# Early attention runs spread over the convolution's slots, and expert rows finished inside the tile loop

## The chip, the cores and the metric

The kernel runs on 1 core of one Trainium2 chip. Times are device microseconds (us) of one execution, from the first to the last thing that the core does. Engines are named as in the profile: PE (TensorE), PEld (its weight loads), DVE (VectorE), ACT (ScalarE), POOL (GpSimd), SP (SyncE); a name with q is the engine's queue.

## What is computed

64 clips of 4000 samples go through seven strided convolutions, each followed by a layer norm over the 128 channels and a gelu; 12 tokens a clip are left. They are projected to 192 features, pass one attention block (6 heads over the 12 tokens of a clip) and one feed-forward block in which each of the 768 tokens uses expert 0 ("common") and the one of 9 experts that its router likes best ("sel").

```
for w, g, b, s in zip(conv_ws, ln_gs, ln_bs, strides):      # 7 layers
    h = gelu(layernorm(conv1d(h, w, s)) * g + b)
h = layernorm(h) @ proj_w + proj_b                           # (64, 12, 192)
h = h + attention(layernorm(h))
x = layernorm(h)
p, routes = max, argmax of softmax(x @ Ws + bs)              # 9 experts
out = expert e: gelu(x @ W1[e] + b1[e]) @ W2[e] + b2[e]
final = common if routes == 0 else p * sel + (1 - p) * common
return h + final
```

## The kernel before

**Convolution.** The work is cut into two passes of 32 clips and 214 groups (layer, up to four time steps). `arranged()` simulates the engines with a small cost model (`Clock`) and writes down an order of 229 slots (`SLOTS`); a slot holds one group or nothing. Every engine walks the slots in that order. In a slot PE convolves its group (line 690 for layer 0, 712 for layers 1 to 4, 700 for layers 5 and 6) and then transposes the group of three slots before (line 723, `LAG` = 3); ACT squares (1277) and applies gelu to the group of three slots before (1297); DVE sums the squares (1025) and normalises the group of the slot before (1031); POOL takes the power -1/2 (547). Layer 0's last group stands in slot 200.

**Early runs.** The tokens are handled in 8 runs of 96. Pass 0's four runs are done while pass 1 is still being convolved. A run has 32 steps (`STEPS`): transposes and matmuls on PE, statistics and copies on DVE, copies and the softmax's exponential on ACT, two-instruction powers on POOL. `STEPS_AT[k]` says which steps every engine appends to its slot k. All steps of a run wait for one another by semaphores; each engine takes them in the order of the slots, so an engine that waits for a step holds back everything behind it. Before, one step goes into each slot up to slot 200 and from there on 2.6 in the mean:

```
credit += 1.0
if credit >= (PACE if free < L0_DONE else PACE_LATE):   # 1.0, 2.6
    credit = 0.0
    free += 1
```

Worked through, this puts run 0 into slots 139 to 170, run 1 into 171 to 200, run 2 into 201 to 211, and run 3 into 211 to 222. The PE steps of a run are `turn_h`, `turn_norm_h`, `project`, `turn_1`, `qkv`, `scores`, `turn_probs`, `values`, `turn_heads`, `out_project`, `turn_2`, `logits`. Behind the slots come the four late runs of pass 1, side by side, with expert 0's work between them.

**Routing and tiles.** Tokens are sorted by expert into rows of `sorted_tokens` in DRAM, each with its own number (column 192); rows that no token fills hold numbers of 768 and over. 13 tiles of 128 rows are then handled: PE transposes a tile (`turn_tile`, 920), multiplies it up (`up`, 930 and 931) and down (`down`, 941), always `turn` of the next tile first; DVE copies the transposed tile (`take`, 1223 and 1224) and adds the bias of the second layer (`result`, 1231); ACT applies gelu (`hidden`, 1391); SP loads the expert's weights and the tile's rows; POOL scatters the result to `chosen_results` by number (644). DVE's order is take 0, take 1, take 2, result 0, take 3, result 1, shares, the sum with expert 0 (`acc`, eight instructions of line 1244), take 4, result 2, and so on. PE may transpose a tile only when the one before is taken.

**End.** When all scatters have landed, SP loads `chosen_results` back in token order (522), DVE adds them times the share p to `acc` (1259), and SP stores `acc` to the output (526).

Of the kernel before, what the change touches and what calls it, by code (L numbers as in the profile page):

```python
# [5 lines left out]
F32 = mybir.dt.float32  # L6
I32 = mybir.dt.int32
F32R = mybir.dt.float32r
ALU = mybir.AluOpType
# [115 lines left out]
def arranged():  # L125


    left = {k: list(v) for k, v in EVERY.items()}
    at, slots, clock = {}, [], Clock()
# [24 lines left out]
    return slots + [None] * LAG  # L154


SLOTS = arranged()
# [35 lines left out]
PACE, PACE_LATE = 1.0, 2.6  # L193
PART = 4
L0_DONE = AT[EVERY[NPASS - 1, 0][-1]]

STEPS_AT = [[] for _ in range(NS)]
free = AT[EVERY[0, 6][-1]] + LAG + 1
credit = 0.0
for r in range(RUNS_A_PASS):  # L200
    for step in STEPS:
        STEPS_AT[free].append((step, r))
        credit += 1.0
        if credit >= (PACE if free < L0_DONE else PACE_LATE):
            credit = 0.0
            free += 1
assert free < NS, free

# [41 lines left out]
def audio_tower(nc, a, out):  # L250
    ctx = ExitStack()
    with ctx:
# [50 lines left out]
        sel = kept  # L303
# [7 lines left out]
        acc = sb("acc", [M, NT, D])  # L311
# [62 lines left out]
        ys_dram = nc.dram_tensor("chosen_results", [TOKENS + P, D], F32, kind="Internal").ap()  # L374
# [67 lines left out]
        s_got = [sem(f"results_here{i}") for i in range(0, NT, 2)]  # L442
        s_fin = sem("sum_done")
# [16 lines left out]
        def _(sp):  # L460
# [60 lines left out]
            for i in range(0, NT, 2):  # L521
                sp.dma_start(sel[:, i:i + 2, :], ys_dram[i * M:(i + 2) * M, :].rearrange("(i p) d -> p i d", p=M)).then_inc(s_got[i // 2], 16)

            for i in range(0, NT, 2):
                sp.wait_ge(s_fin, i + 2)
                sp.dma_start(out.rearrange("(i b) t d -> (b t) i d", i=NT)[:, i:i + 2, :], acc[:, i:i + 2, :]).then_inc(s_out, 16)
            sp.wait_ge(s_out, 16 * NT // 2)
# [3 lines left out]
        def _(gp):  # L531
# [42 lines left out]
            for k, g in enumerate(SLOTS):  # L574
# [29 lines left out]
                if k == 28:  # L604
                    gp.dma_start(ys_dram[0:TOKENS, :].rearrange("(j p) d -> p j d", p=P),
                                 zero[:, 0:D].unsqueeze(1).to_broadcast([P, TOKENS // P, D])).then_inc(s_cleared, 16)
# [26 lines left out]
            gp.wait_ge(s_cleared, 32)  # L633
# [5 lines left out]
            gp.wait_ge(s_numbers, 16)  # L639
            for j in range(NTILE):  # L640
# [3 lines left out]
                gp.indirect_dma_start(out=ys_dram[:, :], out_offset=bass.IndirectOffsetOnAxis(ap=numbers[:, j:j + 1].bitcast(mybir.dt.uint32), axis=0),  # L644
                                      in_=ysb[:, j % 2, :], in_offset=None).then_inc(s_ys[j % 2], 16)
# [327 lines left out]
        def _(ve):  # L973
# [76 lines left out]
            def tokens(step, r):  # L1050
# [3 lines left out]
                x1 = acc[:, r, :]  # L1054
# [171 lines left out]
            def result(j, half, b, first=False):  # L1226
                own = ve.value_load(owni[0:1, bass.ds(j, 1)], min_val=0, max_val=NE - 1)
                ve.wait_ge(e_down, j + 1)
                if not first:
                    ve.wait_ge(s_ys[b], 16 * half)  # L1230
                nc.vector.tensor_tensor(ysb[:, b, :], ps[:, 4 + b, 0:D], b2s[:, bass.ds(own * D, D)], ALU.add).then_inc(e_res, 1)  # L1231
# [4 lines left out]
            take(1, 1, True)  # L1236
            take(2, 0)
# [3 lines left out]
            shares()  # L1241
            for i in range(NT):
                ve.wait_ge(c_kept, i + 1)
                nc.vector.scalar_tensor_tensor(out=acc[:, i, :], in0=kept[:, i, :], scalar=c0[:, i:i + 1],
                                               in1=acc[:, i, :], op0=ALU.mult, op1=ALU.add).then_inc(c_acc, 1)
# [10 lines left out]
            ve.wait_ge(c_acc, NT)  # L1256
            for i in range(NT):
                ve.wait_ge(s_got[i // 2], 16)
                nc.vector.scalar_tensor_tensor(out=acc[:, i, :], in0=sel[:, i, :], scalar=r8[:, 3, i:i + 1],
                                               in1=acc[:, i, :], op0=ALU.mult, op1=ALU.add).then_inc(s_fin, 1)  # L1260
# [3 lines left out]
        def _(ac):  # L1264
# [159 lines left out]
```

## Time and profile before

| | us |
|---|---|
| median of 3 runs | 742.27 (742.12 to 754.79) |
| the profiled execution, its own time | 743.43 |
| its span, first to last instruction | 741.7 |
| convolution alone, up to slot 139 | 0 to 296 |
| convolution with the early runs | 296 to 575 |
| late runs, expert 0, routing | 575 to 671 |
| tiles | 671 to 730 |
| end | 730 to 741.7 |

The profiled execution stands 1.2 us above the median; 1.7 us of its time lie outside the span. PE is busy for 629.7 us of the span (85%), DVE for 362.0, ACT for 321.5, POOL for 274.2. "PEclk" is the clock that PE was granted, as a share of 2.4 GHz: 1.0 is full speed, 0.5 is the lower level of 1.2 GHz. A time in a chain or timeline is counted from the span's start.

### The profile page before, as it was taken

How to read it: one execution, taken by the hardware profiler on the slowest of the kernel's cores; microseconds unless marked ns; L12 is line 12 of the kernel's file. 1: busy time of each engine (PE TensorE's matmuls, PEld its weight loads, DVE VectorE, ACT ScalarE, POOL GpSimd, SP SyncE). 2: the span in 40 equal slices, each digit the busy share in tenths (PEclk: the TensorE clock that was granted, in tenths of full speed). 3: DMA queues.
4: the chain of work that ended last, by engine and by line, in shares of the span. 5: the costliest groups of instructions: out<-in, count | busy, mean ns of one | idle time of the engine just before them, and what ended most of it. 6: DMA issues, size and time to landing. Idle time of an engine off the chain costs nothing.

```text
span 741.7 us, 11372 instructions
## 1 busy us (share of the span) xinstructions
PE 629.7 (85%) x3917; PEld 537.5 (72%) x3918; DVE 362.0 (49%) x748; ACT 321.5 (43%) x584; POOL 274.2 (37%) x364
## 2 busy tenths in 40 slices
PE   5688999999899999978889887766676997999993
PEld 4577888889789888867788676645554547679993
DVE  5846566566555655655556455333222445513112
ACT  3446665666655666545465355323222221221110
POOL 3446665555545555543455234311101300141121
PEclk9989999999999999999999989977655696799998
DMA  3302311111100000000000000000000100045542
GB/s 86 81 28 88 78 59 39 33 33 33 32 2 2 1 1 1 1 1 0 1 2 2 0 1 1 1 0 0 1 0 1 48 0 1 1 113 162 159 140 80
DMA packets 19557, 24.35 MB, mean 33 GB/s; under 512 B 3736, under 2 KB 15492, under 8 KB 19506
## 3 DMA queue, kind: packets, MB, share of 16 engines
q1 hardware_dynamic: 17890, 19.92, 9.3%
q0 software_dynamic: 1456, 3.75, 1.7%
q8 instruction: 31, 0.51, 0.3%
q14 instruction: 20, 0.16, 0.1%
q10 hardware_dynamic: 160, 0.01, 0.0%
HBM read 19.34 MB, written 4.34 MB: 32 GB/s over the span
## 4 chain that ended last, share of the span: by engine, by line
PE 70%; DVE 11%; ACT 8%; issue 7%; DMA 2%; SPq 1%; POOL 1%; DVEq 0%; ACTq 0%; POOLq 0%
PE ps L712 37%; PE ps L723 7%; ACT sq L1277 4%; DVE xh L1031 4%; PE ps L941 3%; ACT hall L1297 2%; PE ps L854 2%; PE ps L930 2%; PE ps L931 2%; PE ps L810 2%; PE ps L847 2%; PE ps L848 2%; DVE ssum L1025 1%; DMA W2s<-in_L_tok_conv_w_dram 1%; PE ps L700 1%
## 5 line engine op out<-in xcount | busy, mean ns | idle before, releaser
L547 POOL TENSOR_TENSOR rstd<-ssum,neghalf 128x4 f32<-128x4 f32 (+3 forms) x214 | 209.9, 982 | 313.0 <-DVE ssum L1025 312.4
L712 PE MATMUL ps<-wt,hall 128*128 128x128 f32 (+1 forms) x1724 | 288.5, 325 | 7.1 <-ACT hall L1297 6.2
L712 PEld LDWEIGHTS ps<-wt,hall 128*128 128x128 f32 x1724 | 261.0, 203 | 29.1 <-DVE xh L1031 5.9
L1025 DVE TENSOR_REDUCE ssum<-sq 128x4 f32<-128x516 f32 (+3 forms) x214 | 141.0, 659 | 228.8 <-ACT sq L1277 228.5
L1277 ACT ACTIVATE sq<-ps 128x512 f32<-128x512 f32 (+3 forms) x214 | 123.8, 579 | 242.3 <-PE ps L712 221.4
L1297 ACT ACTIVATE hall<-ps,lncol 128x512 f32<-128x512 f32 (+2 forms) x208 | 159.8, 768 | 15.2 <-PE ps L723 14.9
L723 PE MATMUL ps<-ident,xh 128*128 128x128 f32 x814 | 128.8, 279 | 25.3 <-DVE xh L1031 23.3
L1031 DVE TENSOR_TENSOR xh<-ps,rstd 128x512 f32<-128x512 f32 (+3 forms) x214 | 140.7, 658 | 5.2 <-POOL rstd L547 4.0
L723 PEld LDWEIGHTS ps<-ident,xh 128*128 128x128 f32 x814 | 97.5, 143 | 42.9 <-DVE xh L1031 36.6
L690 PE MATMUL ps<-w0t,xT 100*128 100x512 f32 x104 | 51.1, 493 | 0.6 <-DVE w0t L1018 0.6
L1391 ACT ACTIVATE hall<-ps 128x768 f32<-128x768 f32 x13 | 10.5, 811 | 57.1 <-PE ps L931 57.1
L644 POOL DMA_INDIRECT chosen_results<-hall,numbers x13 | 12.5, 961 | 60.2 <-DVE hall L1231 58.1
L930 PE MATMUL ps<-hall,spare 128*128 128x128 f32 x156 | 30.2, 275 | 0.0
L931 PE MATMUL ps<-xstb,spare 65*128 65x128 f32 x156 | 30.2, 274 | 0.0
L553 POOL TENSOR_TENSOR veps<-mv,eps 96x1 f32<-96x1 f32 x24 | 4.5, 188 | 66.9 <-DVE mv L1043 66.6
L1231 DVE TENSOR_TENSOR hall<-ps,wt 128x192 f32<-128x192 f32 x13 | 4.6, 356 | 47.0 <-PE ps L941 47.0
L941 PE MATMUL ps<-W2s,hall 128*128 x156 | 27.3, 326 | 0.0
L941 PEld LDWEIGHTS ps<-W2s,hall 128*128 128x128 f32 x156 | 25.1, 190 | 0.0
L930 PEld LDWEIGHTS ps<-hall,spare 128*128 128x128 f32 x156 | 23.7, 191 | 0.1
L931 PEld LDWEIGHTS ps<-xstb,spare 65*128 65x128 f32 x156 | 23.6, 191 | 0.0
L661 PE MATMUL ps<-ident,x 128*100 128x128 f32 x104 | 16.6, 287 | 6.4 <-ACT hall L1297 3.8
L690 PEld LDWEIGHTS ps<-w0t,xT 100*128 100x128 f32 x104 | 20.4, 196 | 1.3 <-DVE w0t L1018 0.7
(226 smaller groups left out, 527.3 us busy)
## 6 DMA issues: line engine op xcount, KB each, us to landing
W2s<-in_L_ffn_W_dram SPq DMA_DIRECT2D x9, 576.0 KB, 4.1
spare<-in_L_ffn_W_dram SPq DMA_DIRECT2D x13, 384.0 KB
spare<-in_L_ffn_W_dram SPq DMA_DIRECT2D x13, 192.0 KB
sorted_tokens<-zero POOLq DMA_DIRECT2D x1, 1254.5 KB, 9.4
hall<-sorted_tokens SPq DMA_DIRECT2D x13, 96.0 KB, 2.3
wt<-in_L_ffn_b_dram SPq DMA_DIRECT2D x1, 864.0 KB, 4.3
W2s<-in_L_tok_conv_w_dram SPq DMA_DIRECT2D x4, 192.0 KB, 3.8
chosen_results<-zero POOLq DMA_DIRECT2D x1, 576.0 KB, 4.0
```

Source lines behind the costliest of these rows:

```text
L547: gp.tensor_tensor(rstd[:, n % YBUF, 0:count], ssum[:, n % YBUF, 0:count], neghalf[:, 0:count], ALU.pow).then_inc(rstd_done, 1)
L661: last = nc.tensor.transpose(tr[m % TRBUF][0:4 * SPAN, j * P:(j + 1) * P], src, ident[:, :])
L690: nc.tensor.matmul(o[:, 0:count * C], xT[:, v % XTR, t0 // STEP[0] % UNIT, :], w0t[:, 0:count * C], start=True, stop=True).then_inc(conv_d ...
L712: last = nc.tensor.matmul(o[:, lo * C:hi * C], h[l - 1][:, (base + i) % RING[l - 1], :], wt[:, taps, :].rearrange("p t c -> p (t c)"), sta ...
L723: last = nc.tensor.transpose(tr[m % TRBUF][:, j * P:(j + 1) * P], xh[:, n % XHBUF, j * C:(j + 1) * C], ident[:, :])
L930: nc.tensor.matmul(o, W1r[:, b, f * P:(f + 1) * P], xst[:, b, :], start=True, stop=False)
L931: last = nc.tensor.matmul(o, W1rb[:, b, f * P:(f + 1) * P], xstb[:, b, :], start=False, stop=True)
L941: last = nc.tensor.matmul(o, ht[:, b, f * P:(f + 1) * P], W2s[:, bass.ds(own, 1), f, :].rearrange("p e d -> p (e d)"), start=(f == 0), sto ...
L1025: nc.vector.reduce_sum(ssum[:, n % YBUF, 0:count], sq[:, n % SQBUF, 0:count, :], axis=X).then_inc(ssum_done, 1)
L1031: nc.vector.tensor_tensor(xh[:, n % XHBUF, 0:count * C].rearrange("p (j c) -> p j c", c=C), ps[:, bank(n), 0:count * C].rearrange("p (j c) ...
L1277: nc.scalar.activation(sq[:, n % SQBUF, 0:count, 0:C], ps[:, bank(n), 0:count * C].rearrange("p (j c) -> p j c", c=C), ACT.Square)\
L1297: nc.scalar.activation(dst, src, ACT.Gelu, bias=lncol[:, 8 + l:9 + l], scale=lncol[:, l:l + 1])\
```

## The change

There are two edits, independent of each other.

1. `arranged()` also returns the planner's PE time at the end of each slot (`ENDS`). The steps of the four early runs are placed by it: the 48 PE steps get due times at equal distances from the first free slot to the last, and each goes into the first slot that is due, at least one slot behind the one before. `norm_h`, `norm_1`, `norm_2` and `exp` open a slot of their own; all other steps share the slot of the PE step ahead of them. Worked through, run 0 gets slots 139 to 158, run 1 160 to 180, run 2 182 to 202, run 3 203 to 224.
2. `shares` and the sum with expert 0 are moved on DVE ahead of take 2. ACT then stores `acc` twice: with the share as a 193rd column to `sums_and_shares` in DRAM, and without it to the output. POOL waits for both stores, and then fetches for each tile, by number, its tokens' sums and shares into `rest` (two buffers, two tiles ahead). DVE's `result` becomes two instructions: rest = bias * share + rest, then ysb = psum * share + rest. POOL scatters these finished rows into the output; numbers of 768 and over are dropped by the bounds check, in both directions. The reload, the last sums, the last stores, and the early clearing of `chosen_results` are gone.

```diff
+        ends.append(clock.pe)
+    for _ in range(LAG):
+        slots.append(None)
+        clock.take(None)
+        ends.append(clock.pe)
+    return slots, ends
...
+begun, spread, count = ENDS[now - 1], ENDS[-1] - ENDS[now - 1], 0
+for r in range(RUNS_A_PASS):
+    for q, step in enumerate(STEPS):
+        if step in TURN_STEPS:
+            due = begun + spread * count / (len(TURN_STEPS) * RUNS_A_PASS)
+            count += 1
+            now = min([k for k in range(now + (count > 1), NS) if ENDS[k] >= due] + [NS - 1])
+        elif step in WAITING:
+            now = min(now + 1, NS - 1)
+        STEPS_AT[now].append((step, r))
...
             for b in range(2):
                 sp.wait_ge(s_ys[b], 16 * ((NTILE - b + 1) // 2))
-            for i in range(0, NT, 2):
-                sp.dma_start(sel[:, i:i + 2, :], ys_dram[i * M:(i + 2) * M, :] ...
-            for i in range(0, NT, 2):
-                sp.wait_ge(s_fin, i + 2)
-                sp.dma_start(out ..., acc[:, i:i + 2, :]).then_inc(s_out, 16)
+            sp.wait_ge(s_out, 16)
...
+            gp.wait_ge(s_kept_acc, 16)
+            gp.wait_ge(s_out, 16)
+            def fetch(j):
+                gp.indirect_dma_start(out=rest[:, j % 2, :], out_offset=None, in_=acc_dram[:, :], in_offset=place(j),
+                                      bounds_check=TOKENS - 1, oob_is_err=False).then_inc(s_rest[j % 2], 16)
+            fetch(0)
+            fetch(1)
             for j in range(NTILE):
                 gp.wait_ge(e_res, j + 1)
                 if j >= 1:
                     gp.wait_ge(s_ys[(j - 1) % 2], 16 * ((j - 1) // 2 + 1))
+                gp.indirect_dma_start(out=out.rearrange("b t d -> (b t) d"), out_offset=place(j), in_=ysb[:, j % 2, :], ...
+                if j + 2 < NTILE:
+                    fetch(j + 2)
...
             def result(j, half, b, first=False):
+                ve.wait_ge(s_rest[b], 16 * (half + 1))
+                nc.vector.scalar_tensor_tensor(out=rest[:, b, 0:D], in0=b2s[...], scalar=rest[:, b, D:D + 1],
+                                               in1=rest[:, b, 0:D], op0=ALU.mult, op1=ALU.add).then_inc(s_biased, 1)
+                ve.wait_ge(s_biased, j + 1)
                 ve.wait_ge(e_down, j + 1)
-                nc.vector.tensor_tensor(ysb[:, b, :], ps[:, 4 + b, 0:D], b2s[...], ALU.add).then_inc(e_res, 1)
+                nc.vector.scalar_tensor_tensor(out=ysb[:, b, :], in0=ps[:, 4 + b, 0:D], scalar=rest[:, b, D:D + 1],
+                                               in1=rest[:, b, 0:D], op0=ALU.mult, op1=ALU.add).then_inc(e_res, 1)
...
             take(1, 1, True)
+            shares()
+            for i in range(NT):
+                ...  acc[:, i, 0:D] = kept[:, i, :] * c0[:, i] + acc[:, i, 0:D]
+            nc.vector.tensor_copy(acc[:, :, D], r8[:, 3, :]).then_inc(c_acc, 1)
             take(2, 0)
             result(0, 0, 0, True)
...
             hidden(1, 1, True)
+            ac.wait_ge(c_acc, 1)
+            ac.dma_start(acc_dram.rearrange("(i p) d -> p i d", p=M), acc[:, :, :]).then_inc(s_kept_acc, 16)
+            ac.dma_start(out.rearrange("(i b) t d -> (b t) i d", i=NT), acc[:, :, 0:D]).then_inc(s_out, 16)
```

## Rows read from the trace of the kernel before

**Rows 1.** The page's granted PE clock, in 40 equal slices of the span.

```profile
PEclk9989999999999999999999989977655696799998
```

**Rows 2.** Stretches: length, each engine's busy time (instructions), PE clock, DMA share, GB/s.

```profile
60.00:296.00 236.00, 220.31 (x1557) 199.75 (x1557) 142.34 (x236) 145.87 (x251) 130.86 (x161) 1.00 0.11 31
296.00:472.00 176.00, 151.60 (x979) 131.83 (x979) 96.04 (x182) 89.52 (x163) 74.03 (x92) 0.94 0.00 1
472.00:575.00 103.00, 70.23 (x316) 53.12 (x314) 30.69 (x77) 26.66 (x57) 14.97 (x23) 0.68 0.00 1
```

**Rows 3.** Squares and layer-0 matmuls by line: 60 to 296, then 296 to 472.

```profile
L1277 ACT ACTIVATE sq<-ps 128x512 f32<-128x512 f32 (+3 forms) x118 | 68.6, 581 | 89.4 <-PE ps L712 89.4
L690 PE MATMUL ps<-w0t,xT 100*128 100x512 f32 (+1 forms) x58 | 27.7, 479 | 0.0
...
L1277 ACT ACTIVATE sq<-ps 128x512 f32<-128x512 f32 x64 | 37.6, 588 | 85.6 <-PE ps L712 80.3 <-PE ps L690 4.5 <-PE ps L700 0.7
L690 PE MATMUL ps<-w0t,xT 100*128 100x512 f32 (+1 forms) x31 | 14.7, 478 | 0.0
```

**Rows 4.** The page's costliest groups: busy us, mean ns of one | idle before.

```profile
L547 POOL TENSOR_TENSOR rstd<-ssum,neghalf 128x4 f32<-128x4 f32 (+3 forms) x214 | 209.9, 982 | 313.0 <-DVE ssum L1025 312.4
L1025 DVE TENSOR_REDUCE ssum<-sq 128x4 f32<-128x516 f32 (+3 forms) x214 | 141.0, 659 | 228.8 <-ACT sq L1277 228.5
L1277 ACT ACTIVATE sq<-ps 128x512 f32<-128x512 f32 (+3 forms) x214 | 123.8, 579 | 242.3 <-PE ps L712 221.4
L1297 ACT ACTIVATE hall<-ps,lncol 128x512 f32<-128x512 f32 (+2 forms) x208 | 159.8, 768 | 15.2 <-PE ps L723 14.9
L1031 DVE TENSOR_TENSOR xh<-ps,rstd 128x512 f32<-128x512 f32 (+3 forms) x214 | 140.7, 658 | 5.2 <-POOL rstd L547 4.0
```

**Rows 5.** Waits, 463 to 575: us in total, times, longest.

```profile
PE ps L803 <- ACT run L1343: 7.7, 2, 4.8
PE ps L758 <- DVE run L1048: 4.5, 2, 2.6
```

**Rows 6.** Timeline about run 0's scores: start, length, count [idle before].

```profile
333.74 0.89 PE L795 MATMUL ps<-km,qT 128*96 128x384 f32 x2 [2.38 <-DVE km L1073]
...
335.14 4.43 PE L712 MATMUL ps<-wt,hall 128*128 128x128 f32 x18
...
339.84 2.80 PE L712 MATMUL ps<-wt,hall 128*128 128x128 f32 x18
```

**Rows 7.** Timeline of the first tiles.

```profile
665.99 0.27 DVE L1224 COPY xstb<-ps 64x128 f32<-64x128 f32 x1
...
671.46 0.81 ACT L1391 ACTIVATE hall<-ps 128x768 f32<-128x768 f32 x1 [2.09 <-PE ps L931]
...
678.56 0.27 PE L920 MATMUL ps<-ident,hall 128*128 128x128 f32 x1
...
679.50 0.21 DVE L1183 TENSOR_REDUCE r<-lgb 96x8 f32<-96x72 f32 x1
...
680.97 2.72 DVE L1244 SCALAR_TENSOR_TENSOR acc<-spare,c,acc 96x192 f32<-96x192 f32 x8
...
684.14 0.33 PE L920 MATMUL ps<-ident,hall 128*128 128x128 f32 x1 [0.56 <-DVE xstb L1224]
```

**Rows 8.** DMA issues: KB each, median us from issue to landing.

```profile
sorted_tokens<-zero POOLq DMA_DIRECT2D x1, 1254.5 KB, 9.4
...
chosen_results<-zero POOLq DMA_DIRECT2D x1, 576.0 KB, 4.0
...
chosen_results<-hall,numbers POOLq DMA_INDIRECT x13, 2.3
```

**Rows 9.** Timeline of the end.

```profile
731.65 0.96 POOL L644 DMA_INDIRECT chosen_results<-hall,numbers  x1 [2.11 <-DMA chosen_results<-hall,numbers]
734.00 1.83 SPq L522 DMA_DIRECT2D spare<-chosen_results  x4
...
737.24 2.38 SPq L526 DMA_DIRECT2D out_dram<-acc  x4
```

More of the change, by code:

```diff
@@ L128, in arranged @@
     left = {k: list(v) for k, v in EVERY.items()}
-    at, slots, clock = {}, [], Clock()
+    at, slots, ends, clock = {}, [], [], Clock()
     def may(g):
@@ L153, in arranged @@
         clock.take(pick)
-    return slots + [None] * LAG
-SLOTS = arranged()
+        ends.append(clock.pe)
[4 more added lines that the diff above has]
+    return slots, ends
+SLOTS, ENDS = arranged()
 NS = len(SLOTS)
@@ L191 @@
          "norm_2", "turn_2", "copy_2", "logits", "keep_logits"]
-PACE, PACE_LATE = 1.0, 2.6
-PART = 4
[L195 to L207, printed above, removed]
+TURN_STEPS = ("turn_h", "turn_norm_h", "project", "turn_1", "qkv", "scores", "turn_probs", "values",
+              "turn_heads", "out_project", "turn_2", "logits")
+WAITING = ("norm_h", "norm_1", "norm_2", "exp")
+STEPS_AT = [[] for _ in range(NS)]
+now = AT[EVERY[0, 6][-1]] + LAG + 1
+begun, spread, count = ENDS[now - 1], ENDS[-1] - ENDS[now - 1], 0
[8 more added lines that the diff above has]
+        STEPS_AT[now].append((step, r))
+PART = 4
 PARTS = ((0, PART), (PART, NT))
@@ L310, in audio_tower @@
         xtb = sb("xtb", [D1 + 1, NT * M])
-        acc = sb("acc", [M, NT, D])
+        acc = sb("acc", [M, NT, D + 1])
+        rest = sb("rest", [P, 2, D + 1])
         SETS = NT - RUNS_A_PASS
@@ L441, in audio_tower @@
         s_numbers = sem("numbers_here")
-        s_got = [sem(f"results_here{i}") for i in range(0, NT, 2)]
-        s_fin = sem("sum_done")
+        s_rest = [sem(f"sums_here{k}") for k in range(2)]
+        s_biased = sem("bias_in_sums")
+        s_kept_acc = sem("sums_stored")
         s_out = sem("s_out")
@@ L604, in _ @@
                 if k == 28:
-                    gp.dma_start(ys_dram[0:TOKENS, :].rearrange("(j p) d -> p j d", p=P),
-                                 zero[:, 0:D].unsqueeze(1).to_broadcast([P, TOKENS // P, D])).then_inc(s_cleared, 16)
+                    gp.memset(rest[:, :, :], 0.0).then_inc(s_zeros, 1)
                 if k == 32:
@@ L639, in _, with place @@
             gp.wait_ge(s_numbers, 16)
+            gp.wait_ge(s_zeros, 4)
+            gp.wait_ge(s_kept_acc, 16)
+            gp.wait_ge(s_out, 16)
+            def place(j):
+                return bass.IndirectOffsetOnAxis(ap=numbers[:, j:j + 1].bitcast(mybir.dt.uint32), axis=0)
+            def fetch(j):
[3 more added lines that the diff above has]
+            fetch(1)
             for j in range(NTILE):
@@ L1227, in result @@
                 own = ve.value_load(owni[0:1, bass.ds(j, 1)], min_val=0, max_val=NE - 1)
+                ve.wait_ge(s_rest[b], 16 * (half + 1))
+                nc.vector.scalar_tensor_tensor(out=rest[:, b, 0:D], in0=b2s[:, bass.ds(own * D, D)], scalar=rest[:, b, D:D + 1],
+                                               in1=rest[:, b, 0:D], op0=ALU.mult, op1=ALU.add).then_inc(s_biased, 1)
+                ve.wait_ge(s_biased, j + 1)
                 ve.wait_ge(e_down, j + 1)
@@ L1236, in _ @@
             take(1, 1, True)
+            shares()
+            for i in range(NT):
+                ve.wait_ge(c_kept, i + 1)
+                nc.vector.scalar_tensor_tensor(out=acc[:, i, 0:D], in0=kept[:, i, :], scalar=c0[:, i:i + 1],
+                                               in1=acc[:, i, 0:D], op0=ALU.mult, op1=ALU.add)
+            nc.vector.tensor_copy(acc[:, :, D], r8[:, 3, :]).then_inc(c_acc, 1)
             take(2, 0)
@@ L1240, in _ @@
             result(1, 0, 1, True)
[L1241 to L1245, printed above, removed]
             with ve.Fori(1, (NTILE - 1) // 2 - 1) as k:
@@ L1255, in _ @@
             result(L, L // 2, 0)
[L1256 to L1260, printed above, removed]
         @block.scalar
```

15 lines of the change are left out of this document (5 added, 10 removed).

## Prediction, made before the changed kernel was run

> **What bounds the kernel now.** I read the page first: PE is busy for most of the span, and its granted clock stays at the full level up to the slices behind 480 us, where it falls to 0.5 to 0.7 [rows 1]. So the place to look is where the early runs' steps stand, and the table of stretches splits it. From 60 to 296 the convolution runs alone, PE busy for 220.3 of 236 us at clock 1.00. From 296 to 472 (runs 0 and 1 and run 2's first step, slots 139 to 202) PE is busy for 151.6 of 176 us at 0.94. From 472 to 575 (runs 2 and 3, slots 203 to 228) it is busy for only 70.2 of 103 us, and at 0.68 [rows 2]. In the last stretch nothing is full: it is a chain of waits run at a low clock. Then I read the waits of that stretch: PE waited 7.7 us for the exponential and 4.5 us for the first norm, each in two instances, one a run [rows 5]. Those are steps that stand in the slot of their own producer. Last I read the timeline of the tiles and of the end, since the second edit works there.
>
> **What a run costs where it is spread.** The listing by line counts the groups: 118 squares in 236 us, 58 of them of layer 0, when the convolution is alone; that is 2.0 us a group. Stretch one has 64 groups, 31 of them of layer 0, the same mixture [rows 2, 3]. Alone they would take 64 x 2.0 = 128 us; they took 176. So two runs at one step a slot cost 48 us, 24 a run. Part of that is waiting. The scores of run 0 began after 2.38 us of waiting for DVE's head copies, and the convolution behind them took 4.43 us, where the next one of the same size took 2.80 [rows 6]: the clock had fallen, so the wait cost 2.4 + 1.6 us. Under the new rule run 0's `scores` comes two slots behind `qkv`, but its head copies stand one slot earlier, in `qkv`'s own, so that a whole convolution covers them. Exponential and `turn_probs` keep their one slot of distance; every PE step keeps at least one slot between itself and the step that it waits for, which is what it had.
>
> **What a run costs where it is packed.** For the last stretch the rate of 2.0 us is no base, since it has a depth: six layers one behind the other. Between a convolution and the next layer's lie a square (0.58), a sum (0.66), a power (0.98), a product (0.66), transposes (about 0.6), and a gelu (0.77) [rows 4], together 4.2 us; six times that is 25 us, and the convolutions between them (one to four time steps; 2.80 us for four [rows 6]) add about 10. At the low clock, and with 13 groups of which some stand in each other's way, I put the stretch without runs at 45 to 55 us, 50 the value taken. So the two packed runs cost 103 - 50 = 53, or 26 each (24 to 29).
>
> **First edit.** It takes run 2 out of the last stretch and puts it into the first, whose slots then hold three runs; only run 3 stays behind.
> - First stretch: 128 + 3c. For c I take 21: the 24 of before, less 3 of the 4.0 us that the scores' wait cost. Bounds: 17, if the waits for the exponential and the norms go too, and 26, the packed price. That is 191 us (179 to 206) for 176, a loss of 15 (3 to 30).
> - Last stretch: 50 and run 3 alone. Its steps now have a slot between them, but the slots are short or empty there, and `qkv` and `scores` still stand ahead of the transposes of slot 211, on the chain. I take 23 (14 to 29, the upper end what a packed run costs): 73 us (64 to 79) for 103, a gain of 30 (24 to 39).
> - Together a gain of 15. The planner's extra call is made before the launch and costs nothing. The late runs begin behind the last gelu as before; run 3's `logits` stand four slots ahead of the end, and if these were late the late runs' first step would wait for them.
>
> **Second edit, the end.** The last scatter is issued at 731.65 and has landed by 734.0, when the reload is issued; the last store is issued by 739.6, and the span ends at 741.7 [rows 9]. All of that behind 734.0 goes: 7.7 us, less some 0.2 for the wait that is left. The last scatters themselves stay one behind the other. The last fetch is issued behind scatter 10, some 4 us ahead of when scatter 11 is ready, so POOL is free again by then.
>
> **Second edit, the first tiles.** This is what pays for it. Shares and sums took DVE from 679.50 to 683.69 [rows 7], 4.2 us; with the new copy of the shares some 4.4. Behind take 1, which ended at 666.26, they end at 670.7. Take 2 is queued behind them, but PE wants tile 2's copy only after tile 0's down, so that costs nothing. ACT's two stores are queued behind the gelu of tile 1, which ends at 672.27 [rows 7]; so they are issued from 672.3. They move 579 + 576 KB. The nearest rows are two fills of DRAM: 576 KB in 4.0 us and 1254 KB, in rows of the same 772 bytes, in 9.4 [rows 8]. So both have landed between 676.3 and 681.7; I take 680, nearer to the second row, as the bytes are the same and tile 3's weights are loaded meanwhile. Then POOL issues the first fetch; indirect scatters of the same size land 2.3 us after their issue [rows 8], so the sums are there at 682.4. Queued behind that wait on DVE are result 0 and then take 3: two instructions of 0.36 (the present result's length) and two copies of about 0.27, some 1.5 us with what lies between. PE is the one that waits: its transposes of tile 4, at 678.56 before, want take 3 done, and come at 684.0. That is a wait of 5.4 us (1.7 to 7.1 by the two rows). What went there before, 0.56 us for take 4 behind the sums [rows 7], is gone. The clock falls in such a wait: by the 1.6 us of [rows 6] at the least, and up to 5 us, the loss if tile 4's up and part of the next are at half speed; I take 2.5. Sum of this part: 5.4 - 0.6 + 2.5 = +7.3 (2.7 to 11.5). The whole second edit is -7.5 + 7.3, as good as zero (-5 to +4).
>
> The Trainium skill (DMA: Bandwidth & Descriptors, Anatomy of one DMA) gives a transfer 2.0 us and its bytes at 436 GB/s, which for the two stores would be an estimate of 4.7 us instead of my 7.7, and the time 3 us less. The same skill (Trainium Kernel Development and Optimization, Key Constraints) says that the queues of SP, ACT and POOL run on the same 16 engines and interleave; that speaks against this edit, whose stores fall among the weight loads, and no row of before shows the two side by side.
>
> In the loop each result has one more instruction on DVE and each tile one more indirect DMA on POOL (0.96 us of POOL, [rows 9]). The fetch is two tiles ahead, and the first of the two instructions is done before `down` ends, so neither is on PE's path; if POOL fell behind, result j + 2 would wait for its fetch, and down of the tile after that for the result. Clearing `chosen_results` less and `rest` more, early in the convolution, cost nothing either way; a POOL that is later there delays powers by under 1 us once.
>
> **Sum.** The profiled execution took 743.4, its span 741.7. Less 15, less 0.2: 728.2 for an execution like it, and 1.2 below that against the median, 727.0; I round towards before, as the two ends of the first edit are not equally far, and say 728. A difference of 2%, 14.8 us, is about what a measurement of this kernel can tell from no change; the forecast lies at that border (727.4).
>
> **Rivals.**
> - *The chain stays.* Run 3's steps alone fill the last stretch as both runs did, because its length is depth and low clock and not the number of steps. For it: the clock there is 0.68, and its empty slots give no cover. Against it: the 12 us of waits that belong to packed steps [rows 5]. The last stretch then takes 88 instead of 73, and the time is 743. Chance 0.2.
> - *The clock falls in the first stretch too: slower than before.* Three runs in the slots of two bring a PE wait every few us, and the clock that was 0.94 goes where the last stretch's was. PE is busy for 152 us there; at 0.78 instead of 0.94 that is 152 x (0.94 / 0.78 - 1) = 31 us more, and the time 759. It decides from a clock of 0.86 on, where the 15 us are eaten up. For it: one wait of 2.4 us was enough to lower the clock [rows 6]. Against it: the distances between steps do not shrink. Chance 0.08.
> - *Both ends good.* A run costs 17 in the first stretch, the last stretch takes 64, and the stores land by 677: 742 - 36 - 5 = 701; half of the way there, below 713. Chance 0.1.
>
> The forecast, 713 to 743, has 0.62. Range: 712 to 746, which leaves out the second rival and most of the third. Faster by over 2%: 0.44, about half of the forecast and all of the third rival. Within 2%: 0.49. Slower: 0.07.
>
> **What would show it.** In the stretches after: the slot of 202 (the 64th square behind 296) at about 487 instead of 472, PE's clock before it at 0.92 or more; the last gelu 73 us later, and waits of PE for the exponential and the norm under 1 us each. Among the tiles: one PE wait of some 5 us ahead of the transposes of tile 4, DVE's wait ended by a DMA, and half clock for one tile behind it; then the old period. At the end, no DMA behind the last scatter. I am wrong if the first stretch grows by over 26 us, if the last keeps over 88, or if DVE waits for a fetch in the loop again and again.

## The result, and the profile after

The changed kernel takes 704.0 us (701.24 to 708.57, four runs); the kernel before, timed with it, 748.5 (742.12 to 755.31, four runs). Two of the four before, 754.79 and 755.31, ran in a slower state, and the ratio, 0.948 with a 95% interval of 0.941 to 0.955, is taken without them: faster by 5%. The forecast was 728 with a range of 712 to 746. The profiled execution took 708.57, the longest of the four, and its span is 706.8, against 743.43 and 741.7.

The granted clock on the page answers to [rows 1]. The long dip from 482 to 593 us (0.5 to 0.7) has become one from 495 to 548 (0.8, 0.7, 0.5). The dip of the late runs, before at 612 to 649, now stands at 565 to 618 (0.8, 0.7, 0.7), and a new one among the first tiles, at 636 to 654 (0.7).

```profile
PEclk9889999999999999998999899999875987797998
```

The stretches answer to [rows 2], in the same columns. Equal times no longer hold equal work, so I cut at the starts of the squares (line 1277 before, 1295 after): from the 139th to the 202nd is what slots 139 to 202 take (the first stretch), from the 202nd to the 213th, which stands in slot 221, what the last slots take (the last stretch). Before:

```profile
296.01:471.83 175.82, 151.43 (x977) 131.67 (x978) 96.03 (x182) 89.34 (x163) 74.03 (x92) 0.94 0.00 1
471.83:567.24 95.41, 66.46 (x303) 50.74 (x302) 29.20 (x72) 24.50 (x51) 13.71 (x21) 0.69 0.00 1
```

After:

```profile
298.97:473.38 174.41, 155.65 (x1032) 135.44 (x1033) 104.02 (x205) 95.30 (x177) 75.72 (x96) 0.95 0.00 1
473.38:526.06 52.68, 41.01 (x249) 33.91 (x247) 21.05 (x49) 19.11 (x38) 11.69 (x17) 0.90 0.00 1
```

The first stretch holds a third run and takes no longer: 174.4 for 175.8. The last holds one run for two and takes 52.7 for 95.4. Where 15 us were to be paid, nothing was; where 30 were to be gained, 43 were. In the waits of PE in the last stretch (465 to 545; total, times, longest) the exponential of [rows 5] (now line 820) and the first norm (now 775, from DVE) no longer appear; the longest of the runs' steps that are left:

```profile
PE ps L812 <- DVE km L1090: 1.7, 1, 1.7
PE ps L827 <- ACT run L1358: 1.4, 1, 1.4
```

The first tiles answer to [rows 7]:

```profile
630.03 0.35 ACTq L1415 DMA_DIRECT2D sums_and_shares<-acc  x1
...
630.41 0.55 ACTq L1416 DMA_DIRECT2D out_dram<-acc  x1
...
643.01 1.05 POOL L650 DMA_INDIRECT rest<-sums_and_shares,numbers  x1 [24.47 <-DMA out_dram<-acc]
...
645.47 0.42 DVE L1246 SCALAR_TENSOR_TENSOR rest<-wt,rest 128x192 f32<-128x192 f32 x1 [16.07 <-DMA rest<-sums_and_shares,numbers]
...
646.78 0.48 PE L937 MATMUL ps<-ident,hall 128*128 128x128 f32 x1 [8.46 <-DVE xstb L1241]
...
647.26 0.64 PE L947 MATMUL ps<-hall,spare 128*128 128x128 f32 x2
```

Read it downward: the sums were done on DVE at 628.93, ACT issues the two stores, the second has landed when POOL may fetch 12.6 us later, DVE has the rows 2.5 us after that, and PE, which stood for 8.46 us, multiplies at half clock (granted 0.50 up to 650; 0.64 for a pair that takes 0.39 at full clock). The DMA issues, as in [rows 8]:

```profile
sums_and_shares<-acc ACTq DMA_DIRECT2D x1, 579.0 KB, 6.8
out_dram<-acc ACTq DMA_DIRECT2D x1, 576.0 KB, 11.7
```

And the end, as in [rows 9]; the span ends 4.5 us behind this issue, 10.0 behind it before:

```profile
702.31 1.00 POOL L659 DMA_INDIRECT out_dram<-hall,numbers  x1 [2.31 <-issue]
```

The spans' difference adds up: +3.0 ahead of the 139th square, -1.4 in the first stretch, -42.7 in the last, -0.3 from there to the first tile, +12.1 from the first tile to the last scatter (67.5, then 79.6), -5.5 behind it; before rounding that is -34.9.

### The profile page after: what moved, and what is told of

It is laid out like the page before. It is cut to its first block, busy times and chain, and to the rows that moved or that the text cites. A ratio compares the mean times of both kernels' runs of the same rounds, so it can differ in the third digit from the quotient of the medians.

```text
span 706.8 us, 11421 instructions
## 1 busy us (share of the span) xinstructions
PE 612.7 (87%) x3917; PEld 528.7 (75%) x3918; DVE 365.3 (52%) x754; ACT 321.9 (46%) x584; POOL 287.7 (41%) x377
## 3 DMA queue, kind: packets, MB, share of 16 engines
q0 software_dynamic: 1936, 3.07, 1.6%
## 4 chain that ended last, share of the span: by engine, by line
PE 72%; ACT 8%; DVE 8%; issue 6%; DMA 3%; SPq 1%; POOL 0%; POOLq 0%; DVEq 0%; ACTq 0%
PE ps L729 38%; PE ps L740 8%; ACT sq L1295 3%; DVE xh L1048 3%; ACT hall L1315 3%; PE ps L958 3%; PE ps L947 2%; PE ps L948 2%; PE ps L871 2%; PE ps L827 2%; DMA out_dram<-acc 2%; PE ps L864 2%; PE ps L865 1%; PE ps L707 1%; DVE ssum L1042 1%
## 5 line engine op out<-in xcount | busy, mean ns | idle before, releaser
L729 PE MATMUL ps<-wt,hall 128*128 128x128 f32 (+1 forms) x1724 | 280.6, 319 | 12.3 <-ACT hall L1315 11.4
L729 PEld LDWEIGHTS ps<-wt,hall 128*128 128x128 f32 x1724 | 254.2, 198 | 33.3 <-issue 10.0
L1315 ACT ACTIVATE hall<-ps,lncol 128x512 f32<-128x512 f32 (+2 forms) x208 | 159.7, 768 | 12.1 <-PE ps L740 11.6
L659 POOL DMA_INDIRECT out_dram<-hall,numbers x13 | 13.4, 1029 | 29.8 <-DVE hall L1252 26.7
L650 POOL DMA_INDIRECT rest<-sums_and_shares,numbers x13 | 13.5, 1036 | 28.1 <-DMA out_dram<-acc 24.5
```

Source lines behind the costliest of these rows:

```text
L729: last = nc.tensor.matmul(o[:, lo * C:hi * C], h[l - 1][:, (base + i) % RING[l - 1], :], wt[:, taps, :].rearrange("p t c -> p (t c)"), sta ...
L1315: nc.scalar.activation(dst, src, ACT.Gelu, bias=lncol[:, 8 + l:9 + l], scale=lncol[:, l:l + 1])\
```

## The experiments

**The edits one by one.** The first edit alone is the kernel before with the new placement loop; the second alone is the changed kernel with the old loop put back:

```diff
-            due = begun + spread * count / (len(TURN_STEPS) * RUNS_A_PASS)
...
+        STEPS_AT[free].append((step, r))
+        credit += 1.0
+        if credit >= (PACE if free < L0_DONE else PACE_LATE):
```

> The first edit alone; the end and the tiles are as before. By the traces of before and after, the last gelu came 41 us earlier (572.0 to 530.9 for the last square), while from the first tile's transpose to the last scatter's issue the tiles took 79.6 us instead of 67.5, and what follows 4.5 instead of 10.1. If these parts add, the second edit costs 6.5 us, this kernel takes about 697 to 701 against 742, and its tiles have the old 67.5 us. The rival, that the tiles are slower for another reason than the second edit (the clock, the place of the loads), has this kernel's tiles at about 80 us too and its time at 710 or more.

> The second edit alone; the early runs stand where they stood. If the two edits add, this is 6 to 7 us slower than before, 748 to 749, with PE waiting about 10 us ahead of the transposes of tile 4. By the prediction it is within 5 us of before with a wait of 5.4 us. A rival in which the edit gains its 7.7 us of the end and the tiles' loss is owed to the first edit has 735.

The first edit alone: 699.1 us (698.37 to 701.23), ratio 0.941 (0.935 to 0.947). Its stretches are 174.6 and 52.6, those of the changed kernel. The second alone: ratio 1.007 (1.004 to 1.011), about 5.5 us slower. Its stretches are 172.3 and 95.4 us (175.8 and 95.4 in the kernel before; the 3.6 us in a stretch that this edit does not touch show how far one profile can be read), and from the first tile to the last scatter it takes 76.7 (67.5 before), with 4.5 behind. PE waits 6.92 us ahead of tile 4's transposes, not some 10. The ratios of the two edits give that of both (0.941 x 1.007 = 0.948): they add up, and the whole gain is the first one's.

**The convolution without runs, and the old rule at an even pace.** The first puts all runs behind the last slot, which shows what the slots take bare. The second keeps one rule for all slots, 1.5 steps to a slot, so that run 2 moves into the first stretch as in the change but the steps aren't placed by time:

```diff
+    for step in STEPS:
+        STEPS_AT[NS - 1].append((step, r))
```

```diff
-PACE, PACE_LATE = 1.0, 2.6
+PACE, PACE_LATE = 1.5, 1.5
-        if credit >= (PACE if free < L0_DONE else PACE_LATE):
-            credit = 0.0
+        if credit >= PACE:
+            credit -= PACE
```

> The kernel before with all steps of the four early runs placed in the last slot, so that the convolution runs without them to its end and the runs follow one after the other with nothing beside them. It measures the two stretches bare. My prediction put them at 128 us (slots 139 to 202) and 50 us (45 to 55, slot 202 to the last gelu). If the last stretch is bare at 40 us or less, it was the base that I had too long and a packed run cost over 30 us; if the first is at 140 or more, a spread run cost 18 or less before, and not 24. The time is some 800 us: a run by itself takes 35 to 45 us.

> The kernel before with the old rule at one even pace: 1.5 steps a slot in the order of the list, whatever they are, so that the four runs begin and end in the same slots as in the changed kernel (139 to 159, 160 to 181, 181 to 202, 203 to 223). Theory 'where the runs stand': the gain of the first edit comes from having one run instead of two in the last stretch, and even counting gives it too: within 6 us of the kernel with the first edit alone, some 697 to 706. Theory 'how the steps are grouped': three runs cost in the first stretch what two did because a PE step stands with its followers, and the norms and the exponential open a slot; without that each of the three costs the 24 us of before, and this kernel takes 25 us or more over the first edit alone, 722 to 735.

Stretches of the kernel with the runs behind (780.1 us, one run):

```profile
297.06:429.52 132.46, 121.67 (x856) 110.19 (x855) 78.55 (x128) 78.79 (x134) 69.08 (x78) 1.00 0.00 1
429.52:472.00 42.48, 29.61 (x189) 25.50 (x187) 12.58 (x23) 13.69 (x25) 9.53 (x11) 0.96 0.00 0
```

Stretches of the even pace (746.6 us, ratio 1.0055, 1.002 to 1.009):

```profile
299.41:515.59 216.18, 171.15 (x1036) 144.89 (x1037) 104.51 (x205) 95.27 (x177) 75.49 (x96) 0.90 0.00 1
515.59:572.48 56.89, 41.71 (x243) 33.86 (x241) 20.56 (x48) 18.72 (x36) 11.71 (x17) 0.90 0.00 1
```

and its longest waits of PE in the first stretch:

```profile
PE ps L738 <- DVE run L1048: 6.9, 3, 3.1
PE ps L803 <- ACT run L1343: 6.4, 2, 3.4
```

So moving run 2 forward is no gain by itself: what the last stretch gives back (38.5 us) the first takes (40.4). With the same three runs in the same range of slots, the even pace pays 27.9 us a run, (216.2 - 132.5) / 3, and the new rule 14.0.

**Two runs only, by the new rule.** If the new rule is what makes a run cheap, two runs spread over the slots where they stood before must be cheaper still.

```diff
-begun, spread, count = ENDS[now - 1], ENDS[-1] - ENDS[now - 1], 0
-for r in range(RUNS_A_PASS):
+begun, spread, count = ENDS[now - 1], ENDS[L0_DONE] - ENDS[now - 1], 0
+for r in range(2):
...
+for r in range(2, RUNS_A_PASS):
+    for step in STEPS:
+        STEPS_AT[free].append((step, r))
...
```

> Placement alone, on the kernel before: runs 0 and 1 by the new rule over the slots that they had (139 to 199 instead of 139 to 200), runs 2 and 3 packed as before. The bare first stretch is 132.4 us (square 138 to square 201); a run cost 21.7 us on top of it before, 14.0 under the new rule with three runs in it, and 27.9 when three were spread by counting. If the rule makes the price, the stretch takes 132.4 + 2 x 14 = 160 us here, 15 less than before, and the kernel about 727. If the price is 14 only because three runs share waits that two would pay too, the stretch stays at 174 to 176 us and the kernel at 742.

717.9 us beside 745.0, one run each. The first stretch:

```profile
295.96:449.15 153.19, 143.09 (x977) 125.72 (x978) 95.72 (x182) 89.20 (x163) 74.12 (x92) 0.98 0.00 1
```

153.2 for 175.8 with the same 977 matmul records and the same two runs: 10.4 a run. The last stretch is unchanged at 96.1.

**Which part of the rule.** Four variants of the first edit alone: no step but the PE steps opens a slot; the other steps stand one slot later where that is free; due times in slots instead of the planner's time; and every other step in the very slot of the PE step that waits for it.

```diff
-WAITING = ("norm_h", "norm_1", "norm_2", "exp")
+WAITING = ()
```

```diff
+for n, (k, step, r) in enumerate(PLACED):
+    if step not in TURN_STEPS and step not in WAITING:
+        ahead = [q[0] for q in PLACED[n + 1:] if q[1] in TURN_STEPS or q[1] in WAITING]
+        k = min([k + 1] + [ahead[0] - 1 if ahead[0] > k else k] if ahead else [k])
...
```

```diff
+ENDS = [float(k) for k in range(NS)]
```

```diff
+    if step not in TURN_STEPS:
+        PLACED[n][0] = min([q[0] for q in PLACED[n + 1:] if q[1] in TURN_STEPS] + [NS - 1])
```

> The first edit alone without its list of steps that open a slot of their own: norm_h, norm_1, norm_2 and exp stand in the slot of the step ahead of them, so that POOL's powers are waited for within a slot; the PE steps stand within one slot of where they stood. Theory 'own slots': DVE then waits for POOL's power ahead of its next group, and ACT for the subtraction, and the price of a run rises from 14 by 4 to 8 us: stretch one 186 to 198 us instead of 174.6, the kernel 712 to 725. Rival 'time between PE steps': it is the due times that make the price, the first stretch stays within 4 us of 174.6 and the kernel at 695 to 705.

> The first edit alone, PE steps and own slots exactly where they are, but the copies and statistics that follow a PE step go one slot later wherever a slot is free ahead of the next step, as in the kernel before (the head copies behind qkv, the division behind values, the affine behind the transposes). Theory 'followers at once': the wait of the scores for the head copies is back (4.8 us for two runs before, none in the first stretch after), and what the clock loses by it: 10 to 20 us more than the first edit alone, 709 to 719. Rival 'time between PE steps': within 5 us of it, 695 to 704.

> The first edit alone, with the due times counted in slots and not in the planner's PE time: the same grouping, the same own slots, the PE steps 1.86 slots apart wherever these are short or long (runs in 139 to 159, 161 to 182, 183 to 204, 206 to 227). Theory 'time between PE steps': short slots of layer 0 bring two dependent steps close together, PE waits for the second, the price of a run in the first stretch goes from 14 to 20 or more, and the last run ends later: 715 to 735. Rival 'grouping and own slots': the price stays at 14 to 16 us, and the kernel within 8 us of the first edit alone, 699 to 707.

> The first edit alone with every PE step in the slot where it is, but all other steps held back to the slot of the next PE step, the one that waits for them. Counted in the bare convolution's time, the room between the last step that a PE step waits for and that PE step goes from 3.1 us in the median (1.2 in the kernel before, 4.9 where two runs were regrouped) to nothing. Theory 'room': PE waits at nearly every step, the clock falls with it, and a run in the first stretch costs 28 us or more instead of 14.0 (the even pace, with a third of its steps without room, cost 27.9); the first stretch 216 us or more instead of 174.6, the kernel 750 to 800. Rival 'even PE steps': it is the even distance of the PE steps that spares the convolution, the waits stay small, and the kernel is within 8 us of the first edit alone, 695 to 707.

694.9, 697.1 and 704.9 us in one run each, with first stretches of 173.2, 174.8 and 175.2: none of the three details moves that stretch by more than 1.4 us, and the three theories by which one of them would cost 10 us or more did not hold. The fourth takes 851.9 us, also one run and above the 750 to 800 expected. It keeps the PE steps exactly where the fast version has them; only the producers have moved to their consumers. All but 1.6 us of PE's waits in its first stretch are for steps of the runs:

```profile
298.93:598.96 300.03, 210.50 (x1032) 174.16 (x1033) 105.81 (x205) 97.11 (x174) 75.78 (x96) 0.77 0.00 1
```

That says what to measure. (This variant is "no room" in the table below.) I give each slot the time of its square in the kernel with the runs behind (an empty slot that of the last square ahead of it), and call the time from the slot of the step that a PE step waits for to its own slot its *room*: the convolution that PE has to do meanwhile. A run's price splits into more busy time of PE and more idle time against the bare stretch, both from the windows:

```
slots 139 to 202   runs  length  PE busy   per run: price = busy + idle   median room
bare                 0   132.46   121.67
before               2   175.82   151.43            21.7 = 14.9 + 6.8       1.16
after                3   174.41   155.65            14.0 = 11.3 + 2.7       3.07
even pace            3   216.18   171.15            27.9 = 16.5 + 11.4      1.16
no room              3   300.03   210.50         55.86 = 29.61 + 26.25     0
two runs, new rule   2   153.19   143.09            10.4 = 10.7 - 0.3       4.91
behind slot 202
bare                 0    42.48    29.61
before               2    95.41    66.46            26.5 = 18.4 + 8.0       0
after                1    52.68    41.01            10.2 = 11.4 - 1.2       4.05
even pace            1    56.89    41.71            14.4 = 12.1 + 2.3       0
no room              1    76.28    50.00            33.8 = 20.4 + 13.4      0
```

A run is at most 10.7 us of work for PE: that is what it adds to PE's busy time where PE waits only 0.5 us in all for steps of the runs (two runs, new rule). Whatever it costs above that is PE standing for a producer, and its busy time drawn out by the lower clock that goes with the standing: 0.98 at a room of 4.91, 0.95 at 3.07, 0.94 and 0.90 at 1.16, 0.77 at 0. The three variants above fit in: rooms of 3.51, 2.59 and 3.62 us, prices of 13.6, 14.1 and 14.2. The median is a rough measure, though. Before and even pace share 1.16 and pay 21.7 and 27.9; in the very slot of the step that they wait for stand 2 of 23 PE steps before and 11 of 33 at the even pace (none of 33 in the change).

**The last stretch.** There the change alters two things for run 3: its room, and that it is alone. So here is run 3 alone, packed by the old rule (as `credit` goes back to 0, its 2.6 means three steps to a slot):

```diff
+LAST_RUN = 211
...
-for r in range(RUNS_A_PASS):
+for r in range(RUNS_A_PASS - 1):
...
+now, credit = LAST_RUN, 0.0
+for step in STEPS:
+    STEPS_AT[now].append((step, RUNS_A_PASS - 1))
+    credit += 1.0
+    if credit >= 2.6:
...
```

> The first edit alone, but run 3 placed by the old rule: 2.6 steps to a slot, slots 211 to 221, where the new rule has it in 203 to 224. Runs 0 to 2 stand as in the first edit alone. With one run packed, the median of the convolution time between a PE step and the step it waits for is 0 us in the last stretch (4.05 with the new rule, 0 in the kernel before). If that room is what a run's price there hangs on (theory), run 3 costs what each of the two packed runs cost: 23 to 29 us on the bare 42.5, so the last stretch from square 201 to 212 takes 66 to 72 us where it took 52.6, with waits of PE for the exponential and the first norm of some 2 to 5 us each, and the time is 13 to 19 us above the first edit alone. If two packed runs cost more because they stand in each other's way (rival), a single one stays near 10: 53 us, and the time does not move.

```profile
467.30:533.16 65.86, 47.44 (x250) 37.21 (x249) 20.91 (x49) 19.56 (x39) 11.72 (x17) 0.78 0.00 0
```

65.9 us: one packed run costs 23.4 (busy 17.8, idle 5.6; median room 0), 2.3 times what it costs with room, and nearly as much as each of two. It is the packing, not company. The median room is not all of it: run 3 at the even pace has median room 0 too, but half as many steps to a slot (1.5, slots 203 to 223), and costs 14.4. The time, one run, rose by less than the stretch and less than the 13 to 19 us expected, to 708.1 beside 700.4: its first stretch was 171.8 us, 2.6 under that of the first edit alone beside it, and what stands ahead of it was 2.2 us shorter, which I can't account for. The waits are spread otherwise than I wrote: none exceeds 2.2 us.

**The first tiles.** Three kernels try to save the second edit. One lets the fetch wait only for the sums' store, and the first scatter for the other; one splits the wait and moves shares and sums in among expert 0's results as well; one joins that with the variant without own slots.

```diff
             gp.wait_ge(s_kept_acc, 16)
-            gp.wait_ge(s_out, 16)
...
             fetch(1)
+            gp.wait_ge(s_out, 16)
```

```diff
...
+            shares()
+            nc.vector.tensor_copy(acc[:, :, D], r8[:, 3, :])
+            for i in range(PART):
+                with_common(i)
             for k in range(FIRST_ITEMS, len(ITEMS)):
                 common_result(k)
+                if ITEMS[k][2] is not None and ITEMS[k][2] < NT - 1:
+                    with_common(ITEMS[k][2])
...
-            hidden(0, 0, True)
-            hidden(1, 1, True)
             ac.wait_ge(c_acc, 1)
```

> The changed kernel with POOL's wait for the two stores split: the fetches wait for the store of the sums alone, and only the first scatter waits for the store to the output. After, the two stores landed 6.8 and 11.7 us behind their issue, and the fetch went out at once behind the second. If that wait is what the second edit costs, the first fetch goes out 5 us earlier, PE's wait ahead of tile 4 falls from 9.7 to about 5 us, and the kernel takes 697 to 700 instead of 704. If the fetch's own time or the clock behind the wait is what costs, it stays at 702 or more.

> The split wait, and the shares and the sums with expert 0 made while expert 0's last results come in, when DVE is idle for 1.6 us between two of them; so both stores go out about 5.7 us earlier, ahead of the tiles' weight loads. The first fetch should land some 10 us earlier than in the changed kernel, ahead of tile 4's turn: no wait of PE there, no low clock, and only the gain of the end is left, 690 to 694, below the 699 of the first edit alone. If something else holds the tiles (POOL's two transfers a tile, DVE's two instructions), they keep more than 70 us and the kernel 697 or more.

> The kernel with the early sums and without the list of steps that open a slot of their own (one look had 694.9 instead of 699.1 with the old end). If the two are independent, 686 to 690; if the own slots made no difference beyond chance, the same as with the early sums alone, within 2 us.

The split wait: 705.0 us (ratio 0.9453, 0.9396 to 0.9511), no better than the change and not the 697 to 700 hoped for. Its fetch:

```profile
628.74 0.35 ACTq L1415 DMA_DIRECT2D sums_and_shares<-acc  x1
...
635.36 1.06 POOL L649 DMA_INDIRECT rest<-sums_and_shares,numbers  x1 [17.99 <-DMA sums_and_shares<-acc]
...
642.05 0.42 DVE L1246 SCALAR_TENSOR_TENSOR rest<-wt,rest 128x192 f32<-128x192 f32 x1 [13.83 <-DMA rest<-sums_and_shares,numbers]
```

It is issued 6.6 us after the store instead of 13.0, but its rows come 6.7 us later instead of 2.5: the other store and the weight loads run beside it (the DMA engines are 0.71 busy in those 6.7 us, 0.03 in the 2.5). So the wait moved from the store to the fetch, and PE still stood 7.3 us.

The early sums: 699.1 us (697.2 to 700.8), ratio 0.9386 (0.9349 to 0.9423). The first store is issued 1.0 us behind the first tile's transposes instead of 7.3; from the first tile to the last scatter it is 70.4 us where the change has 79.6, 3 above the old 67.5, and the shorter end makes up for it: the time of the first edit alone, not the 690 to 694 expected. The wait ahead of tile 4 is gone, but PE waits 2.82 us ahead of tile 3 instead, for that tile's own rows: SP's load of them landed 5.04 us after its issue, 2.75 with the first edit alone.

The third took 709.2 where 686 to 690 were expected, or the early sums' time within 2 us, though its stretches are 173.3 and 52.6. What is longer lies where its code is that of the early sums alone: the late runs and routing, from the 213th square to the first tile, took 109.8 us; 97.6 with the early sums alone. That stage, with the early sums alone:

```profile
526.53:624.09 97.56, 85.04 (x354) 57.36 (x354) 44.61 (x140) 23.34 (x63) 17.53 (x34) 0.78 0.11 30
```

and with both:

```profile
524.08:633.90 109.82, 95.92 (x355) 60.68 (x355) 44.57 (x140) 23.43 (x63) 17.51 (x34) 0.70 0.09 27
```

The same code is granted 0.70 instead of 0.78 (third column from the end).

**Is there a better version?** So the 694.9 us of the variant without own slots had to be timed, beside the first edit alone.

> The first edit alone, with no step but the PE steps opening a slot of its own; seen once at 694.9 us. Theory: the two stretches that the placement touches are those of the first edit alone (173 to 175 and 52 to 53 us), and the 4 us that it was ahead by in one look came from the granted clock in the stretch of the late runs, which no edit touches; then it is within 1% of the first edit alone, on either side. Rival: the rule without own slots is the better one by some 4 us and stays so: 693 to 697 us, below the interval of the first edit alone.

> The first edit alone once more, on the same chip as the two kernels beside it: 697 to 702 us, ratio 0.935 to 0.947. It is the base for both: the one with run 3 packed is compared with it in the last stretch, the one without own slots in the whole time.

The first edit alone: 700.4 us (698.68 to 700.69), ratio 0.9417 (0.9353 to 0.948). Without own slots: 695.07, 695.71, 711.73 and 712.35; the mean clock of the first two was 0.94 to 0.95, that of the others 0.92. In its profiled execution, of 695.07, the two stretches are 173.2 and 52.4, and the untouched stage behind them takes 93.0 us at a clock of 0.83, 96.6 at 0.77 with the first edit alone. So what the variant was ahead by is for the most part the clock of that stage, as I had it, and its median of 703.7 is within 1%; but no execution stands there: two were some 5 us (0.7%) below the first edit alone and two 11 to 12 above, and of these two no trace was kept. It is not shown to be better. As a kernel I would take the first edit alone, or the change with the early sums: 699.1 each, some 5 us below the change by the medians.

## Why the prediction was wrong

*The reading of the kernel before* held. The last stretch was a chain of waits at a low clock; the two bases were near: 128 us for the first stretch, 132.5 measured; 50 for the last up to 575, and 50.1 measured in the same terms (the last gelu begins 49.4 us behind the 202nd square with the runs behind, 102.3 before; 103 - 52.9). The second agreement is in part luck: 35 us of depth had been raised to 50 for a low clock and for groups in each other's way, and bare the stretch runs at 0.96.

*The price of a run in the first stretch* is the step that failed: c was put at 21 (17 to 26), and it is 14.0. I took the 24 us of a run before as its cost, less part of one wait, because "every PE step keeps at least one slot between itself and the step that it waits for, which is what it had". That counts slots. A slot is anything from one layer-0 matmul of 0.48 us to a convolution of 2.80 [rows 3, 6]. Before, the median room was 1.16 us, with 14 of 23 PE steps under 1.3; after the first edit it is 3.07 with 9 of 33 (the even pace: 24 of 33, and 27.9 us a run). So the waits did not stay: listed waits of PE in the first stretch fell from 24.6 to 18.8 us with one run more, where the bare convolution has 10.8, and busy time per run fell from 14.9 to 11.3 with them. Of the single waits, that of `scores` is gone, as I had said (4.8 us in two before); those for the exponential, for which I had promised no change, went from 2.0 us in two to 6.2 in three, and the price fell all the same.

*Run 3 in the last stretch* failed the same way: 23 (14 to 29), measured 10.2 in the same terms (the last gelu begins 59.6 us behind the 202nd square; 60.3 where I said 73). I let the steps that still have none or little room set the price. `scores` and `turn_2` do have none by the table of slots, but `turn_probs`, `out_project`, `qkv` and most others have 3.5 to 7 us, and that was enough to take the clock from 0.69 to 0.90. The packed single run, 65.9 us at 0.78, shows that the spreading did it.

*The second edit's end* was put at -7.5 and gave -5.5. All that stood behind 734.0 did go, but not down to nothing: 4.5 us pass from the last scatter's issue to the end, of which its landing is 2.3 [rows 8], so about 2 more remain than I left.

*The first tiles* were put at +7.3 (2.7 to 11.5) and cost 12.1, 9.3 in the kernel with the second edit alone. The place is right: one wait of PE ahead of tile 4's transposes, DVE released by a DMA, half clock behind it, then the old period (4.85). The term that was mis-sized is the landing of the stores: 7.7 us said, 11.7 measured for the second (8.6 with the second edit alone), both wanted by the fetch; so PE waited 8.46 us (6.92) and not 5.4. By the Trainium skill (DMA: Bandwidth & Descriptors, Anatomy of one DMA: 2.0 us and the bytes at 436 GB/s, fitted to DMAs that GpSimd issues, where ACT issued these) an estimate for the two was 4.7 us; the trace does not agree, and the fill of [rows 8] was no measure either, with the weight loads beside the stores. The rule of the Trainium skill that I set against the edit (Trainium Kernel Development and Optimization, Key Constraints: the queues interleave on the same 16 engines) agrees with the fetch of the split wait, 6.7 us beside the traffic and 2.5 behind it. So the second edit is a loss of 6.6 us in the traces of before and after, 3.8 in that of the edit alone, and about 5 in the times, where I said zero.

*The sum.* 16.4 us too many in the first stretch (+15 for -1.4), 12.7 in the last (-30 for -42.7), 6.8 too few in the second edit (-0.2 for +6.6), 2.7 more from the untouched stages: that is 19.6, from my 728.2 to the 708.6 of the profiled execution; the median is 4.6 below that. The rival "both ends good" had the right direction, but its 17 a run was not low enough. The rivals that went the other way did not come: the clock of the first stretch rose by 0.01, and the chain of the last did not stay. The even pace shows that the feared mechanism is real, though: there the clock fell to 0.90 and all of the gain was lost.

## What to carry to other kernels

Price a step on an in-order engine by the work that the waiting engine has between producer and consumer, in time and not in slots. The work of the added steps alone is the floor of their price (under 11 us a run here), the rest is waits and the clock that goes with them, and most of it was had back here. And a store that a later load waits for is priced with the traffic that it will run beside.

## What the runs showed of the hardware

- Two stores of 579 and 576 KB landed 6.8 and 11.7 us after their issue beside the tiles' weight loads (6.0 and 8.6 with the second edit alone), 5.5 and 7.4 us where they were issued one tile earlier; a fill of 576 KB took 4.0 [rows 8].
- An SP issue of a weight load took 1.84 us while the stores ran, 0.48 to 0.51 otherwise.
- ACT loads a table ahead of each run's exponential and another ahead of the next gelu, 1.28 us each. The first is part of the exponential's price: in the kernel before, run 3's load stood at 551.75 to 553.03, inside the 2.92 us that PE waited for that exponential.
- The stage of the late runs and routing took 96.8 us with the first edit alone and 93.0 without own slots, but 97.6 and 109.8 in the same two placements with the early sums, at mean clocks of 0.77, 0.83, 0.78 and 0.70. The placement of the early runs does not touch that code. What decides its clock is open; it sets how far the times of single runs above can be read.
